# Third attention stage: the value banks emptied by ACT and DVE in turn

## The edit

Within each V operation, ACT copies the banks m[1], m[1] + 2, ... to SBUF and DVE those between them. ACT gets banks 0 and 2 of the first three and 3 and 5 of the last three, DVE gets 1 and 4; for batch 0, whose six are made together, ACT gets 0, 2 and 4. Each engine does them at V's place in the plan. Waits, bank order and PE's work are as before.

```diff
@@ -773,7 +773,7 @@
                     elif op == "Q2":
                         scaled_product(("q", m), sq_all, bq_all, s["q_rows"])
                     elif op == "V":
-                        for i in range(*m[1:]):
+                        for i in range(m[1] + 1, m[2], 2):
                             bank, copied = sb.get(v, ("v", m[0], i))
                             if m[0] >= 2:
                                 v.wait_ge(s["weighed"], 8 * m[0] - 8)
@@ -855,6 +855,13 @@
                                 a.wait_ge(s["weighed"], m - 3)
                             a.activation(probsT[m % 4][:, 4 * q:4 * q + 4, :],
                                          bank[0:KC, :].rearrange("p (i n) -> p i n", i=4), ACT.Copy).then_inc(copied, 1)
+                    elif op == "V":
+                        for i in range(m[1], m[2], 2):
+                            bank, copied = sb.get(a, ("v", m[0], i))
+                            if m[0] >= 2:
+                                a.wait_ge(s["weighed"], 8 * m[0] - 8)
+                            a.activation(values[m[0] % 2][:, 2 * i:2 * i + 2, :],
+                                         bank[0:KC, :].rearrange("p (j n) -> p j n", j=2), ACT.Copy).then_inc(copied, 1)
                     elif op == "Y2":
                         copy_pair(("oqT", m), xqT, bf=True)
```

## The computation

```python
def _L2_xattn_ref(x, cond, mask, wq, bq, wk, bk, wv, bv, wo, bo):
    def _dyn_quant(x):
        s = jnp.maximum(jnp.max(jnp.abs(x), axis=-1, keepdims=True) / 127.0, EPS)
        q = jnp.clip(jnp.round(x / s), -127.0, 127.0)
        return (q, s)
    ...
    q = _w8a8_linear(x, wq, bq).reshape(B, N, H, D).transpose(0, 2, 1, 3)
    k = (cond @ wk.T + bk).reshape(B, L, H, D).transpose(0, 2, 1, 3)
    v = (cond @ wv.T + bv).reshape(B, L, H, D).transpose(0, 2, 1, 3)
    scores = jnp.einsum('bhnd,bhld->bhnl', q, k) * inv_sqrt_d + mask[:, None]
    attn = jax.nn.softmax(scores, axis=-1)
    o = jnp.einsum('bhnl,bhld->bhnd', attn, v)
    o = o.transpose(0, 2, 1, 3).reshape(B, N, C)
    return _w8a8_linear(o, wo, bo)
...
    x = x + jnp.tanh(g_xattn[2]) * _L2_xattn_ref(_layernorm(x, axis=-1), ctx_2048, mask_BxSxS2_ff0, L2_xattn_wq, ...)
```

## Where the time went without the edit

| | |
|---|---|
| median of three runs | 4793.55 us |
| profiled execution, its own time | 4788.1 us |
| its span | 4786.3 us |
| busy over the span: PE, DVE, ACT, POOL | 84%, 55%, 42%, 34% |
| busy in 2440 to 2540 us (inside the stage): PE, DVE, ACT, POOL | 89.19, 68.11, 60.87, 14.62 us of 100 |
| DVE copy of a value bank, 125x512 f32 (L780) | 96 of them, 691 ns median |
| ACT copy of a transposed bank, 125x512 f32 (L856) | 598 ns mean |
| ACT exponential, 128x1500 (L849) | 1542 ns mean |

### Its profile

The page is one execution under the profiler, slowest core; times in us unless marked ns, Lnnn a source line. Parts: engine busy times, 40 slices in busy tenths (PEclk is TensorE's granted clock), DMA queues, the critical chain, the costliest instruction groups (busy, mean ns, idle before and its releaser), DMA issues. The chain is left out here.

```text
span 4786.3 us, 79212 instructions
## 1 busy us (share of the span) xinstructions
PE 4039.2 (84%) x30154; PEld 3351.4 (70%) x30154; DVE 2614.7 (55%) x5937; ACT 2007.9 (42%) x3334; POOL 1614.0 (34%) x1130
## 2 busy tenths in 40 slices
PE   6999359996868799779988876689999999999977
PEld 5777248885756644367777764379999999999963
DVE  5787554446757511256676654545555555555542
ACT  5788223332212211146666552334444444445421
POOL 3333013332212122111111100655566556556521
PEclk9999669997989899879999998889999999999988
DMA  4333025530000033021111111601011011001002
GB/s 126 107 105 92 26 88 170 161 87 1 1 1 1 25 102 91 27 71 44 49 46 38 52 49 32 157 27 31 27 31 32 23 31 36 23 27 31 27 1 70
DMA packets 168188, 259.26 MB, mean 54 GB/s; under 512 B 75916, under 2 KB 141644, under 8 KB 159036
## 3 DMA queue, kind: packets, MB, share of 16 engines
q1 hardware_dynamic: 167820, 254.25, 17.8%
HBM read 236.25 MB, written 17.98 MB: 53 GB/s over the span
## 5 line engine op out<-in xcount | busy, mean ns | idle before, releaser
L692 DVE CUSTOM_DVE_ANT_0 xh_soft<-xh_s,xh_mask 128x500 f32<-128x500 f32 x768 | 487.1, 675 | 114.9 <-PE xh_s L604 109.0
L614 PE MATMUL xh_t<-tables,xh_soft 128*125 128x128 f32 x3072 | 421.2, 290 | 23.1 <-ACT xh_probsT L856 14.7
L614 PEld LDWEIGHTS xh_t<-tables,xh_soft 128*125 128x125 f32 x3072 | 379.9, 196 | 81.6 <-issue 42.2
L876 POOL TENSOR_TENSOR xh_ctx_low<-xh_ctxT,xh_ctx_high 128x1000 fp32r<-128x1000 f32 x96 | 223.8, 2349 | 560.9 <-ACT xh_ctx_high L836 557.2
L856 ACT ACTIVATE xh_probsT<-xh_t 125x512 f32<-125x512 f32 x640 | 340.2, 598 | 172.4 <-PE xh_t L614 171.9
L849 ACT ACTIVATE xh_soft<-xh_soft,xh_neg_max 128x1500 f32<-128x1500 f32 x256 | 393.2, 1542 | 23.9 <-DVE xh_neg_max L700 23.9
L1343 DVE CUSTOM_DVE_ANT_0 xg_soft<-xg_s,xgw_mask 128x500 f32<-128x500 f32 x384 | 246.5, 677 | 284.2 <-PE xg_s L1253 283.4
L1442 POOL TENSOR_TENSOR xg_soft<-xg_soft,xg_recip 128x1500 f32<-128x1500 f32 x128 | 344.0, 2687 | 10.0
L1397 ACT ACTIVATE xg_soft<-xg_soft,xg_neg_max 128x1500 f32<-128x1500 f32 x128 | 198.1, 1548 | 333.1 <-DVE xg_neg_max L1347 333.1
L1277 PE MATMUL xg_o<-xg_probsT,xg_values 125*128 125x224 f32 x1536 | 303.0, 354 | 6.2 <-ACT xg_probsT L1404 5.2
L1277 PEld LDWEIGHTS xg_o<-xg_probsT,xg_values 125*128 125x128 f32 x1536 | 287.2, 191 | 7.2 <-ACT xg_probsT L1404 5.6
(11 more groups left out here) (483 smaller groups left out, 10508.8 us busy)
## 6 DMA issues: line engine op xcount, KB each, us to landing
xh_ctxT<-ctxT SPq DMA_DIRECT2D x32, 1500.0 KB, 7.4
xh_values<-ctx SPq DMA_DIRECT2D x16, 1500.0 KB
x_ctxT<-ctxT SPq DMA_DIRECT2D x16, 1500.0 KB, 22.3
x_ctx_rows<-ctx SPq DMA_DIRECT2D x16, 1500.0 KB
xgw_raw<-ctxT SPq DMA_DIRECT2D x48, 500.0 KB, 4.0
f1b_weight<-f_weights SPq DMA_DIRECT2D x32, 448.0 KB, 4.5
xh_mask<-mask_BxSxS_ff SPq DMA_DIRECT2D x32, 328.1 KB
f1b_wgu<-f_wgu SPq DMA_DIRECT2D x33, 256.0 KB, 2.7
```

The lines of the kernel that those rows point to most:

```text
L614: mm = pe.transpose(bank[0:KC, i * 128:(i + 1) * 128], soft[m % 8][:, n * KC:(n + 1) * KC], ident)
L692: v.tensor_tensor_reduce(soft[m % 8][:, j * THIRD:(j + 1) * THIRD], bank[:, 0:THIRD], add, 1.0, -3.0e38, ALU.add, ALU.max, tops[g % 2][:, ...
L876: g.tensor_tensor(ctx_low[b % copies][:, :, cols], ctxT[:, :, cols], whole(ctx_high[b % copies][:, :, cols]), ALU.subtract).then_inc(s["lo ...
```

## Forecast, written ahead of the run

PE was taken to set the pace in the third attention stage, busy about 89 of every 100 us. Gain of 8.5 x 7, 60 us, less some 8 us cost, gave net 52 us: 4741 us, range 4727 to 4770.

## Measured

The kernel now needs 1.4% less time.

The changed kernel takes 4726.45 us, the median of four runs (4721.42 to 4730.49), beside 4792.76 us for the kernel before, four runs too. The ratio is 0.9859, with a 95% interval of 0.9841 to 0.9876: about 66 us less.

A forecast was written before the change was run, and what follows sets the result against it.

The forecast's parts named there:

- The main cause: At the end of seven two-batch tiles, DVE's quantising steps avoid POOL's operations, removing PE's wait of 6.3 us per tile.
- the timing: At each tile, DVE's chain moves up about 1.4 us, ending near 2427.2, before POOL starts near 2427.4 instead of 2426.80.
- what a late ACT takes back at the tile: At each tile, ACT, with three exponentials behind the split, becomes late for the query copy: 1.3 us taken off.
- The gain before that deduction: Per tile, PE's wait of 6.3 us and about 3.5 us of half-clock stretch go: together 9.8 us.
- half clock: From PE's restart through the transposes at each tile, the slow stretch behind the wait goes: about 3.5 us gained.
- the cost: ACT's first copies hold up the next exponentials over 15 even and 8 plain odd groups: some 8 us in all.
- The other part: In 8 plain odd groups, ACT's copies hold up the next exponentials: up to 0.4 us each.
- The strongest other side: Chain still meets POOL; about half of ACT's 63 copies delay exponentials: 4812 us; slower by over 0.2% had chance 0.04.

## Review

### Why the prediction was right in its mechanism and short in its size

**The main cause, as forecast: DVE's quantising chain no longer meets POOL.** At the end of seven tiles of two batches each, DVE had three steps of 1.75, 2.3 and 2.3 us where the same steps take 0.35, 0.29 and 0.29 us without POOL, and while they lasted DVE freed no score bank and PE waited 6.3 us. With the sixth value bank on ACT all of them take 0.35, 0.29 and 0.29 us and that wait is gone. The stretch with a tile's end in it, measured from one of DVE's copies of transposed probabilities to the same copy a group later, went from 32.01 to 22.59 us, seven times. The runs bind it to the overlap from both sides: the kernel before, with POOL merely held until the chain was done, took 4736.37 us against 4790.79, and the changed kernel, with the chain held until POOL could start, took 4799.14 us. Sharing the copies is not the cause: with half of them on ACT but the last one on DVE the kernel took 4794.14 us, with only the last one on ACT 4731.03 us.

What the Trainium skill says in "SBUF — State Buffer", section "SBUF: two separate sides", fits this: VectorE and GpSimd (DVE and POOL here) share a port pair that is "an exclusive lock, not a bandwidth split", for VectorE operations in a two-port mode or with two SBUF inputs. The traces agree as to length: a held step lasts about one POOL operation (2.31 us; POOL's took 2.38 us in the mean there). They agree also in that not every operation is held: the maximum over 256 columns took 0.42 us in the middle of POOL's run (in the run with the chain held), and the masked score reductions, which read PSUM, took 0.67 us (in the changed kernel). In which mode the held steps ran no run shows.

**Right: the timing, by a thin margin.** The forecast had DVE's chain move up by 1.4 us and POOL back by 0.6 us, the length of ACT's own copy, so that the chain would end 0.2 us ahead of POOL. Counted from the end of PE's last value product, the chain moved up by 1.4 us and POOL back by 0.4 us only, and the chain ends 0.05 us before POOL begins, in all seven tiles. That is a quarter of the room forecast, so that it sufficed is in part luck. That POOL is not itself held back there is seen from its start, 1.1 us after ACT's split begins, as before the change. Both shifts seem to be needed, an estimate from these times: POOL 0.4 us earlier would have begun 0.07 us before the last step, and with the chain 1.4 us later it would have begun before all three. Neither shift was tried alone.

**The step that failed: what a late ACT takes back at the tile.** The forecast took 1.3 us off each tile, 9.1 us in all, because ACT would be late with the query copy. ACT, with the sixth copy, the split and three exponentials in a row, makes PE wait for that copy 0.5 us, and the group behind the tile becomes 0.29 us longer: 2.0 us over seven tiles. In the runs whose ACT is not late there (the last bank on DVE; POOL held; the chain held) this wait is absent and that group takes 22.80 or 22.81 us, as before the change, against 23.09.

**The gain before that deduction was a little too high.** The forecast was 9.8 us a tile, 6.3 us of wait and 3.5 us of half clock behind it; measured are 9.42 us, 66.0 us in all. PE restarts 6.4 us earlier. The half clock cost 2.9 us: from PE's restart to the transposes the changed kernel takes 2.93 us at full clock, where the forecast had put 2.3 us by a group without the tile's work, and before the change it was 4.73 us; the transposes give the other 1.13 us. The two errors are probably partly one: the 0.6 us by which PE comes later than forecast to the query copy make ACT that much less late.

**Wrong in size and in place: the cost.** The forecast was 8 us. Of this, 4.5 us were for ACT's copies in the first three banks of each batch, 15 times 0.3 us, and they came to nothing: with only the last bank on ACT the groups were as slow as in the changed kernel (23.12 and 23.75 us against 23.09 and 23.75), and with the first, third and fifth on ACT as fast as before (22.80 and 23.36 us against 22.80 and 23.35). That ACT's waits for those banks use up slack which the exponentials had is my reading; no run tested it. The other part, up to 0.4 us in each plain group behind a sixth bank, was right: 0.40 us, seven times. There PE waits longer for transposed probabilities, 12.4 us in all where it was 9.2. Together the cost is 3.1 us.

**The sum.** By the forecast's terms 68.6 us of gain, less 9.1 and 7.7 us, make 52 us. Measured are 66.0, less 2.0 and 3.1 us, 60.9 us. Not forecast were 1.0 us at the first group, whose cause I did not follow (it is absent with only the last bank on ACT and with the last bank on DVE), and 3.4 us outside the measured stretch, which is less than the runs of one kernel differ by. With these it is the 65 us by which the span shrank.

**The strongest other side, named in the forecast, did not come.** It was that the chain would still meet POOL and half of the 63 copies lie on the path, 4812 us. Its first half is what the run with the chain held shows: 4799 us. Its second half, 19 us, was far too high: the copies cost 5.1 us, late query copy included.

### What to carry to other kernels

When an engine that is not the busiest makes the busiest one wait, look at the durations, not only at the order: a step that takes eight times its length beside another engine's work is the sign, and a single wait that keeps the two apart is the cheapest way to see what it costs. Moving work to another engine may pay through one instruction of many; here 1 bank in 6 carried the whole gain and nearly all of what was given back. A margin of 0.05 us between two engines holds only as long as nothing near it changes, so an order that matters is better written down as a wait. Such a wait was tried in the kernel before alone, not on top of the change.

### What the runs showed of the hardware that was not expected

A short wait can cost PE's clock, and not every time. In the kernel before with POOL held until the chain was done, PE waits 0.86 and 0.26 us at each of the seven tiles, in the same places. Granted clock (the value behind the busy times of PE, PEld, DVE, ACT and POOL) in two such stretches:

```profile
2218.00:2232.00 14.00, 12.68 (x172) 9.52 (x171) 10.95 (x33) 10.35 (x14) 6.97 (x3) 1.00 0.05 11
2402.00:2415.00 13.00, 11.86 (x151) 9.17 (x150) 8.53 (x27) 8.34 (x11) 6.97 (x3) 0.82 0.01 2
```

In the first, PE stayed at full clock, 2.4 GHz, and its 12 transposes took 1.57 us; in the second it fell to half, 1.2 GHz, and they took 2.92 us. It fell in three of the seven tiles. The stretch with the tile's end in it took 25.53 to 26.59 us there, 23.10 to 24.03 us in the other four. In the changed kernel the clock was 1.00 from 2140 to 2640 us, though PE waited up to 1.0 us at a time there; before the change it was 0.94. What decides between the two was not found.

Which instructions are held depends on where POOL stands, and their total hardly does. With the chain starting beside POOL, the layernorm step took 2.55 us and the last step 0.29; before the change it was the other way round, 0.41 and 2.31 us. With the two steps between, it is 6.6 and 6.8 us. The layernorm step is listed as begun 0.04 us before POOL's operation, and it was the one held; POOL's three operations took 7.0 us, as in the changed kernel, where nothing was held.
